# One Strassen step turned into two for the encoder and decoder products, with block sums made in place

**Profiler page.** One profiled execution on the slowest core, in us unless ns is written; L12 is line 12 of the kernel. 1 busy time (PEld: TensorE's weight loads), 2 busy tenths in 40 slices (PEclk: granted clock), 3 DMA queues, 4 the chain that ended last, 5 costly groups with the idle time before them and its releaser, 6 DMA issues.

```text
span 2476.5 us, 25128 instructions
## 1 busy us (share of the span) xinstructions
PE 2444.3 (99%) x10752; PEld 2022.1 (82%) x10752; DVE 1025.8 (41%) x592; ACT 844.4 (34%) x785; POOL 932.6 (38%) x844
## 2 busy tenths in 40 slices
PE   8979999999999999999999999999999999999999
PEld 6868878888888888888888888888888888888887
DVE  4424455435454534445334333453345343333343
ACT  3323334333332333233243333433333333332332
POOL 5956557576587666667200000460005500000000
PEclk9989999999999999999999999999999999999999
DMA  9999999999999999999755445894558945444552
GB/s 397 380 394 377 356 403 386 396 390 409 413 385 394 408 404 388 396 400 400 286 179 187 138 164 200 317 394 163 180 175 343 362 137 178 153 137 143 187 173 74
DMA packets 158079, 727.32 MB, mean 294 GB/s; under 512 B 17808, under 2 KB 17808, under 8 KB 126352
## 3 DMA queue, kind: packets, MB, share of 16 engines
q1 hardware_dynamic: 68976, 402.68, 43.8%
q0 software_dynamic: 88704, 323.00, 33.7%
q10 hardware_dynamic: 288, 0.02, 0.0%
HBM read 557.87 MB, written 167.77 MB: 293 GB/s over the span
## 4 chain that ended last, share of the span: by engine, by line
PE 87%; DMA 7%; POOL 5%; issue 1%; DVE 0%; ACT 0%; POOLq 0%; SPq 0%
PE ps L432 29%; PE ps L434 29%; PE ps L433 29%; DMA we_sum<-terms 3%; DMA x_sum<-terms 3%; POOL terms L298 1%; POOL terms L280 1%; POOL terms L296 1%; POOL terms L294 1%; DMA terms<-xT 1%; POOL terms L292 1%; POOL terms L290 0%; DMA w_raw<-we_sum 0%; POOL we_sum L304 0%; DVE w_lo L388 0%
## 5 line engine op out<-in xcount | busy, mean ns | idle before, releaser
L432 PE MATMUL ps<-a_hi,w_hi 128*128 128x512 f32 x3584 | 1397.3, 390 | 28.2 <-DVE w_lo L388 28.2
L433 PE MATMUL ps<-a_lo,w_hi 128*128 128x512 f32 x3584 | 1396.5, 390 | 0.0
L434 PE MATMUL ps<-a_hi,w_lo 128*128 128x512 f32 x3584 | 1396.4, 390 | 0.0
L386 DVE TENSOR_TENSOR a_lo<-a_raw,a_hi 128x1024 fp32r<-128x1024 f32 x224 | 346.3, 1546 | 1269.0 <-ACT a_hi L328 1269.0
L432 PEld LDWEIGHTS ps<-a_hi,w_hi 128*128 128x128 f32 x3584 | 674.2, 188 | 169.4 <-issue 29.4
L434 PEld LDWEIGHTS ps<-a_hi,w_lo 128*128 128x128 f32 x3584 | 674.1, 188 | 140.4
L433 PEld LDWEIGHTS ps<-a_lo,w_hi 128*128 128x128 f32 x3584 | 674.3, 188 | 140.1
L328 ACT ACTIVATE a_hi<-a_raw 128x1024 fp32r<-128x1024 f32 x224 | 237.3, 1059 | 1471.0 <-PE ps L434 1460.6
L388 DVE TENSOR_TENSOR w_lo<-w_raw,w_hi 128x2048 fp32r<-128x2048 f32 x224 | 593.5, 2650 | 150.2 <-ACT w_hi L330 150.2
L330 ACT ACTIVATE w_hi<-w_raw 128x2048 fp32r<-128x2048 f32 x224 | 426.3, 1903 | 48.9 <-DMA w_raw<-we_sum 42.0
L298 POOL TENSOR_TENSOR terms<-terms 128x1024 f32<-128x1024 f32 x112 | 289.3, 2583 | 16.0 <-DMA terms<-f_raw 12.9
(11 more groups left out here) (20 smaller groups left out, 302.8 us busy)
## 6 DMA issues: line engine op xcount, KB each, us to landing
w_raw<-we_sum SPq DMA_DIRECT2D x64, 1024.0 KB, 8.0
w_raw<-wd_sum SPq DMA_DIRECT2D x64, 1024.0 KB, 6.9
w_raw<-w_enc SPq DMA_DIRECT2D x48, 1024.0 KB, 7.7
terms<-w_enc POOLq DMA_DIRECT2D x96, 512.0 KB, 9.5
terms<-w_dec POOLq DMA_DIRECT2D x96, 512.0 KB, 9.7
w_raw<-w_dec SPq DMA_DIRECT2D x48, 1024.0 KB, 8.2
terms<-f_raw POOLq DMA_DIRECT2D x96, 512.0 KB, 8.9
we_sum<-terms POOLq DMA_DIRECT2D x64, 512.0 KB, 9.2
```

The lines of the kernel that those rows point to most:

```text
L386: dve.tensor_tensor(a_lo[:, s, :], a_raw[:, r, :], a_hi[:, s, :].bitcast(f32), ALU.subtract).then_inc(a_split, 1)
L432: pe.matmul(ps[n][:, :], w_hi[:, s, w], a_hi[:, s, x], start=start, stop=False, skip_group_check=True)
L433: pe.matmul(ps[n][:, :], w_hi[:, s, w], a_lo[:, s, x], start=False, stop=False, skip_group_check=True)
L434: last = pe.matmul(ps[n][:, :], w_lo[:, s, w], a_hi[:, s, x], start=False, stop=stop, skip_group_check=True)
```

**Old kernel.**

- time of the profiled execution: 2478.52 us
- its span: 2476.5 us
- granted TensorE clock, mean: 0.997
- VectorE busy: 1025.8 us (41%)
- ScalarE busy: 844.4 us (34%)
- GpSimd busy: 932.6 us (38%)
- DMA moved: 727.32 MB, mean 294 GB/s

**Computes.**

```python
B, L, D, F = (1024, 2, 1024, 4096)      # r_x has 2048 rows
f = jax.nn.relu(jnp.einsum('bld,ldf->bf', x, W_enc) + b_enc)
x_hat = jnp.einsum('bf,lfd->bld', f, W_dec) + b_dec
```

**Change tried.** The work now has four passes: the encoder for each half of F, then the decoder for each half of F, over all 2048 rows. A pass is two nested Strassen steps: seven outer products (O1 to O7), each made of seven inner products of 1024-square halves cut again to 512-square blocks. An inner product has two chunks of 1024 columns of `a` and of `w`.

- The four blocks of an outer operand are loaded into five (`a`) or six (`w`) slots of 2048 columns. Outer sums (S1 to S4, T1 to T4) are made by GpSimd-issued accumulating DMA loads onto a slot, after ScalarE negated it where the recipe asks for that. Sums that are used again are kept in DRAM.
- Inner sums are made by VectorE in the slots: eight operations of 128x2048 for each outer product.
- Every inner product is evacuated from one half of PSUM while the other half is filled, into one of two buffers of four quarters; accumulating DMAs add one buffer, or a spilled one, onto the other. The second decoder pass adds its result onto the output in DRAM.
- GpSimd no longer computes.

The core of the diff:

```diff
--- before.py
+++ after.py
...
-KP = 2
-NT = 8
...
-RAW = 3
-SLOTS = 2
...
+KT = 4
+COLS = KT * N
+HALF = COLS // 2
+NT = 4
+PAIRS = NT // 2
+A_SLOTS, W_SLOTS, RING = 5, 6, 3
+PASSES = [("enc", 0), ("enc", 1), ("dec", 0), ("dec", 1)]
+O1, O2, O6, O5, O4, O3, O7 = range(7)
+OUTER = [("A11", "B11"), ("A12", "B21"), ("S2", "T2"), ("S1", "T1"), ("A22", "T4"), ("S4", "B22"), ("S3", "T3")]
+RECIPES = {
+    "A11": ("A11", False, []), "A12": ("A12", False, []), "A22": ("A22", False, []),
+    "S1": ("A21", False, ["A22"]), "S2": ("A11", True, ["A21", "A22"]),
+    "S3": ("A21", True, ["A11"]), "S4": ("S2", True, ["A12"]),
+    "B11": ("B11", False, []), "B21": ("B21", False, []), "B22": ("B22", False, []),
+    "T1": ("B11", True, ["B12"]), "T2": ("B12", True, ["B11", "B22"]),
+    "T3": ("B12", True, ["B22"]), "T4": ("T2", True, ["B21"]),
+}
+POSITIONS = 7
+FRESH_BANK = [True, True, False, False, False, True, False]
+A_OF = ["11", "11", "11", "22", "21", "12", "11"]
+W_OF = ["11", "E", "E", "E", "12", "21", "22"]
+SUB_OF = ["11", "22", "21", "21", "22", "11", "12"]
+FIRST_PART = [True, True, True, False, False, False, True]
+LAST_PART = {"21": 3, "22": 4, "11": 5, "12": 6}
+A_BLOCKS = ["11", "21", "22", "12"]
+W_BLOCKS = ["11", "12", "22", "21"]
+OUTERS = len(PASSES) * len(OUTER)
+PRODUCTS = OUTERS * POSITIONS
...
+def is_kept(u, side):
+    (kind, half), o = what(u)
+    name = OUTER[o][side]
+    if kind == "enc" and half == 0 and name in ("S1", "S2", "S3", "S4"):
+        return True
+    return name == "T2" or name == "S2" and kind == "dec"
...
-        a_hi = sb("a_hi", [P, SLOTS, A_COLS], f32r)
-        w_hi = sb("w_hi", [P, SLOTS, W_COLS], f32r)
-        a_raw = sb("a_raw", [P, RAW, A_COLS])
-        w_raw = sb("w_raw", [P, RAW, W_COLS])
-        part_a = sb("part_a", [P, NT, N])
-        terms = sb("terms", [P, SUM_SLOTS, 3, A_COLS])
...
+        a_raw = sb("a_raw", [P, A_SLOTS, COLS])
+        w_raw = sb("w_raw", [P, W_SLOTS, COLS])
+        a_hi = sb("a_hi", [P, RING, HALF], f32r)
+        a_lo = sb("a_lo", [P, RING, HALF], f32r)
+        w_hi = sb("w_hi", [P, RING, HALF], f32r)
+        w_lo = sb("w_lo", [P, RING, HALF], f32r)
+        quarter = [sb(f"quarter{b}", [P, 4, NT * N]) for b in range(2)]
+        ps = [ctx.enter_context(nc.psum_tensor(f"ps{i}", [P, 2 * N], f32)) for i in range(2 * PAIRS)]
...
         @block.sync
...
+            for step in range(STEPS):
+                u, pos = divmod(step, POSITIONS)
+                v = u + 1
+                if pos == 0:
+                    if u >= 1 and v < OUTERS:
+                        sp.wait_ge(a_split, chunks(u - 1, 6))
+                        sp.wait_ge(w_split, chunks(u - 1, 6))
+                    load(v, 0, "11")
+                    load(v, 1, "11")
+                if pos == 3 and v < OUTERS:
+                    sp.wait_ge(w_summed, SUMS_EACH * u + T1)
+                    load(v, 1, "12")
+                    sp.wait_ge(a_split, chunks(u, 3))
+                    load(v, 0, "21")
+                    sp.wait_ge(w_split, chunks(u, 3))
+                    load(v, 1, "22")
+                if pos == 4 and v < OUTERS:
+                    sp.wait_ge(a_split, chunks(u, 4))
+                    load(v, 0, "22")
+                if pos == 5 and v < OUTERS:
+                    sp.wait_ge(w_split, chunks(u, 5))
+                    load(v, 1, "21")
+                    sp.wait_ge(a_summed, SUMS_EACH * u + S4)
+                    load(v, 0, "12")
...
         @block.gpsimd
...
+            def add_term(u, side, b, i):
+                if u >= OUTERS:
+                    return
+                _, (_, negate, terms) = recipe(u, side)
+                if i >= len(terms):
+                    return
+                s = SLOT[side][u][b]
+                wait_source(pool, u, side, terms[i], b)
+                if i > 0:
+                    pool.wait_ge(term_added[side][s], TERMS_BEFORE[side, u, b] + 16 * i)
+                elif negate:
+                    pool.wait_ge(negated, NEG_COUNT[u, side, b])
                 else:
+                    pool.wait_ge(loaded[side][s], FIRST[side, u, b])
+                pool.dma_start(raw[side][:, s, :], source(u, side, terms[i], b), accum_op=ALU.add).then_inc(term_added[side][s], 16)
+            def keep(u, side, b):
+                if u >= OUTERS or not is_kept(u, side):
+                    return
+                name = OUTER[u % len(OUTER)][side]
+                wait_loaded(pool, side, u, b)
+                pool.dma_start(source(u, side, name, b), slot(side, u, b)).then_inc(kept[side][SLOT[side][u][b]], 16)
+            def add_buffers(u, s):
+                m = main_buffer(u)
+                q = u * POSITIONS + LAST_PART[s]
+                wait_evac(pool, q, PAIRS - 1)
+                pool.dma_start(part(1 - m, s), part(m, s), accum_op=ALU.add).then_inc(added[1 - m][s], 16)
+            def add_spilled(u, s):
+                m = main_buffer(u)
+                i, j = AT[s]
+                pool.wait_ge(added[1 - m][s], ADDED[u, 1 - m, s])
+                wait_stored(pool, m, s, STORED[of_outer(u, O4), m, s])
+                pool.dma_start(part(m, s), spilled[u // len(OUTER), i, j, :, :], accum_op=ALU.add).then_inc(added[m][s], 16)
+            def add_result(u, b, c, s):
+                wait_complete(pool, u, b, s)
+                w = u - len(OUTER)
+                for at, block_of in output_of(w):
+                    if block_of == c:
+                        wait_stored(pool, at, s, STORED[w, at, s])
+                pool.dma_start(result(u, c, s), part(b, s), accum_op=ALU.add).then_inc(final_stored[b][s], 16)
+            for step in range(STEPS):
+                u, pos = divmod(step, POSITIONS)
+                v = u + 1
+                q = step - 1
+                w, sub = q // POSITIONS, SUB_OF[q % POSITIONS]
+                if 0 <= q < PRODUCTS and LAST_PART[sub] == q % POSITIONS and w % len(OUTER) in (O2, O7):
+                    add_buffers(w, sub)
+                if pos == 2:
+                    for i in range(2):
+                        add_term(v, 0, "11", i)
+                        add_term(v, 1, "11", i)
+                    keep(v, 0, "11")
+                    keep(v, 1, "11")
+                if pos == 4:
+                    add_term(v, 1, "12", 0)
+                if pos == 5:
+                    add_term(v, 0, "21", 0)
+                    add_term(v, 1, "22", 0)
+                    add_term(v, 1, "12", 1)
+                    add_term(v, 0, "21", 1)
+                    add_term(v, 1, "22", 1)
+                if pos == 6:
+                    add_term(v, 0, "22", 0)
+                    add_term(v, 0, "22", 1)
+                    keep(v, 1, "12")
+                    keep(v, 0, "21")
+                    keep(v, 1, "22")
+                    keep(v, 0, "22")
+                if pos == 0 and u < OUTERS and u > 0:
+                    add_term(u, 1, "21", 0)
+                    add_term(u, 1, "21", 1)
+                    keep(u, 1, "21")
+                if pos == 1 and u < OUTERS and u > 0:
+                    add_term(u, 0, "12", 0)
+                    add_term(u, 0, "12", 1)
+                    keep(u, 0, "12")
+                q = step - 2
+                w, sub = q // POSITIONS, SUB_OF[q % POSITIONS]
+                if 0 <= q < PRODUCTS and LAST_PART[sub] == q % POSITIONS and w % len(OUTER) == O7:
+                    add_spilled(w, sub)
+                for w, b, c, s in FINISH_AT.get(step, []):
+                    if what(w)[0] == ("dec", 1):
+                        add_result(w, b, c, s)
         @block.scalar
...
+            def make_hi(q, c):
+                u, pos = divmod(q, POSITIONS)
+                t = 2 * q + c
+                r = t % RING
+                cols = slice(c * HALF, (c + 1) * HALF)
+                if t >= RING:
+                    act.wait_ge(tiles_done, tile_done(t - RING, NT - 1))
+                if c == 0:
+                    wait_operand_a(u, pos)
+                act.activation(a_hi[:, r, :], slot(0, u, A_OF[pos])[:, cols], ACT.Copy).then_inc(a_hi_made, 1)
+                if c == 0:
+                    wait_operand_w(u, pos)
+                act.activation(w_hi[:, r, :], slot(1, u, W_OF[pos])[:, cols], ACT.Copy).then_inc(w_hi_made, 1)
...
+            def finish(u, b, c, s):
+                (kind, half), _ = what(u)
+                no, ni = AT[c][1], AT[s][1]
+                wait_complete(act, u, b, s)
...
+            for step in range(STEPS):
+                if step < PRODUCTS:
+                    make_hi(step, 0)
+                    make_hi(step, 1)
+                if step == 1:
+                    act.wait_ge(biases_loaded, 32)
+                if 0 < step <= PRODUCTS and BY_ACT[step - 1]:
+                    evacuate(step - 1)
+                for u, b, c, s in FINISH_AT.get(step, []):
+                    if what(u)[0] != ("dec", 1):
+                        finish(u, b, c, s)
```

(262 more changed lines are left out.)

424 lines of the change are left out of this document (120 added, 304 removed).

**Predicted.** The prediction took TensorE to bound the kernel: 2139 us of matmuls, plus 42 for VectorE, 80 for accumulates and added buffers, and 20 for start and end, gave about 2280 us, range 2190 to 2440.

**After the run.** New time over old: 1.043, so slower.

The kernel takes 2584.57 us (median of four runs, 2582.09 to 2585.99) against 2478.09 us before: slower by a factor of 1.043, 95% interval 1.0412 to 1.0448. The profiled execution has a span of 2583.5 us.

The account below looks back on a forecast made before the run.

Parts of the forecast that it names:

- The gain on TensorE: Matmuls on TensorE: 9408 in place of 10752 at 227.3 ns each, so 305.6 us leave the path.
- The VectorE term: VectorE's subtractions, sums and evacuations: 66 of 76 us per outer product, with 1.5 us lost in each of 28.
- the late prices: VectorE's costs late in the earlier profile: 1226 ns per 1024-column low-part subtraction, 2293 ns per 2048-column sum.
- The way to a slower kernel that the forecast named as the strongest: Busy DMA keeps VectorE at 1796 and 2880 ns, 86 us an outer, kernel near 2510 us; slower given 0.13.
- The 42 us: 1.5 us lost in each of 28 outers; in three products VectorE needs about 38 us against TensorE's 33.
- the ring of three chunks: Slack between VectorE and TensorE in the three products that hold seven of an outer's eight sums.
- the allowance for the accumulates: Accumulating loads and added buffers: 15 us plus 5 us a pass, 80 us in all.
- The first part, 60 us: Two accumulates in a row for S2 and T2 probably outlast their outer once in each pass: 15 us a pass.
- The second, 20 us: ScalarE, working in order, waits for added buffers before it finishes a block: 5 us a pass.
- The start and end, "about 20": Start of the kernel and the chain of additions after the last product: about 20 us added.

**Why the prediction was wrong.**

It forecast 2280 us, range 2190 to 2440, and a gain. The kernel takes 2584.57 us and loses 4.3%.

**The main cause.** The change moved the sums from GpSimd's arithmetic to DMAs that add onto their destination (accumulates), and such a DMA moves 200 GB/s where a plain one moves 391. With the 204 accumulates made plain, and every byte, queue, order and wait kept, the kernel took 2288.15 us: 296 us of the 446 by which it stands above TensorE's 2139 us are that price. In bytes the change looks cheap, 559.38 MB for 727.32 before. In time of the 16 DMA engines it is not: the two large queues took 77.5% of 2476.5 us before, 1919 us, and take 75.9% of 2583.5, 1961 us, after, to be done beside 2139 us of matmuls. Over three outer products of the first pass that follow one another, O2, O6 and O5, the engines had 0.75 x 97.3 + 0.98 x 121.0 + 0.84 x 92.9 = 270 us of work, against 229 us of matmuls. In the 40 stops of TensorE longer than 1 us the DMA engines were busy for 0.93 of the time.

That this is mostly time in the DMA, and not products waiting for one step after another, was shown for the second terms of S2 and T2, 28 accumulates. Without them the kernel took 2422.07 us; with the same 28 issued onto a tensor that nobody reads and nobody waits for, 2547.42 us. So 125 of the 162 us that they cost are the time they take from other transfers, in the DMA engines or ahead of them in the one software queue.

**The gain on TensorE was right.** 9408 matmuls in place of 10752, 305.6 us, was read correctly: an outer product that isn't disturbed takes 76.3 us. But stops bring a second bill: the mean granted clock was 0.59 in the 18.2 us stop of O2 and 0.84 over O6 of the first pass, and TensorE's 9408 matmuls took 75.5 us more than at the price of before.

**The VectorE term was too large, its price right.** The forecast took the late prices, 1226 and 2293 ns, on the ground that GpSimd's arithmetic made the early ones (1796 and 2880 ns) dear. After the change GpSimd computes nothing, and the low parts took 1221 and 1219 ns on average, the 2048-column sums 2286 to 2293. In O6 of the first pass, with a DMA share of 0.98, they took the same. The Trainium skill, "SBUF — State Buffer", "Who interferes with whom", says the same: a VectorE instruction with two SBUF inputs contends with a GpSimd instruction that reads SBUF, and DMA doesn't contend with compute engines. This trace agrees. The way to a slower kernel that the forecast named as the strongest, that busy DMA keeps VectorE dear at 86 us per outer product, therefore did not happen, though the time it named (2510 us) was nearer than the forecast. The 42 us set down for the three inner products in which VectorE has most of its sums were nothing: the outer products O4 and O3 lose no time with VectorE 66 us busy in 76, so the ring of three chunks held.

**The step that failed is the allowance for the accumulates:** "15 us a pass for the first and 5 for the second, 80 us". In its place the products lost 369 us, 294 in stops and 75 by the slower clock. The first part, 60 us, was for the sums S2 and T2 of O6, the only ones with two terms, once a pass. The place was right and the size was not: O6 alone lost 194 us, 49 a pass. The second, 20 us, was for ScalarE waiting until buffers were added; the other outer products together lost 175 us, O1 48, O2 47, O5 46 and O7 34. Not all of that is buffers: with the 140 operand terms alone made plain O5 lost 2 us and O2 13, with the 64 result additions alone made plain O1 lost 12. The forecast priced an accumulate as one load that lands a little later. It should have counted the engines' time: O6 asks for 8 loads, 16 accumulates in three of four passes, and 8 kept sums. At the rates above that is about 22 + 84 + 21 = 127 us of DMA beside 76 us of matmuls, with results of O2 still to be added, and no slot free to start sooner than one outer ahead. The rates were not in the trace before, which holds no accumulate; but nothing in it supported so small an allowance either. The Trainium skill, "DMA: Bandwidth & Descriptors", "SDMA does more than copy", lists an add that reduces two streams inside the DMA engine. The measured half rate would go with two reads for one write, but no run here shows the mechanism.

**The start and end, "about 20", were 10.7 + 64.9 us.** Three accumulates follow one another behind the last matmul. With the 64 result additions alone made plain the end took 31.4 us.

**What is left open.** With all accumulates plain O6 still loses 91 us over the four passes. The DMA engines were full in those stops as well (a share of 1.01 at 427 GB/s in the first, 7.6 us long), so this rest is the amount of data that O6 asks for in a short time, or the order and the late start of its transfers; the runs do not separate these. The order of the steps carries about 37 of the 162 us of the 28 second terms. ScalarE's waits in its finishes, which put the bias on and wait for a buffer addition, did not explain the stop in O2: with those of O2 moved three inner products later O2 stopped no more, O6 stopped by nearly as much longer (18.5 us for 21.2 in the first pass), and the kernel took 2576.79 us. No run issued the transfers in another order or spread them over more queues.

**What to carry to other kernels.**

Count a change's DMA in engine time, not in bytes, and per stretch, not per kernel: bytes fell by 23% here and engine time rose by 2%. Sums made by accumulating loads were paid twice here, in the time of the DMA engines and as a step in the chain ahead of their use, so before they replace an engine's arithmetic, measure one. And where the average demand on a second resource comes close to the first's (here 1961 us of DMA beside 2139 us of matmuls, 92%), look at its bursts and at how far ahead they can start. That a deeper prefetch than one outer product would have helped here was not tried.

**What the runs showed of the hardware.**

- An accumulating DMA of 128 rows of 8 KB ran at 200 GB/s over all 204, and at 214 GB/s from DRAM to DRAM; plain transfers on the same software queue ran at 391 GB/s. Before the change that queue moved 323.00 MB in 0.337 x 2476.5 = 835 us, 387 GB/s, so it is the add that costs, not the queue. Where the operand terms alone or the result additions alone still added, the same working gives 199 and 203 GB/s.
- A DMA share near 1 does not by itself stop TensorE. O3 of the first pass ran at 0.94 without a stop, and before the change a stretch of 500 us from 300 us on had a share of 1.01 with TensorE busy for 497.49 us: there the sums were made ahead of their use by GpSimd, into DRAM.

```profile
300.00:800.00 500.00, 497.49 (x2189) 411.44 (x2188) 229.88 (x125) 178.72 (x171) 330.84 (x290) 1.00 1.01 398
```

- With GpSimd computing nothing, VectorE's sums of 128x2048 hardly varied. The row of the first of them in the kernel after gives least, median and largest ns over the whole run:

```profile
L596 DVE TENSOR_TENSOR a_raw<-a_raw x28: 2291/2293/2294, 15.7 to 2430.2; 128x2048 f32<-128x2048 f32 x28
```
